# Layer-1 routing with the router columns stationary, in a two-layer mixture-of-experts kernel

### Which function is being tuned?

```python
x = x + _L0_ffn_ref(_L0_cond_ref(x, fside, fside, L0_w, L0_u, cond), router_scale, gate_w, gate_up, down, scale)
x = x + _L1_ffn_ref(_L1_cond_ref(x, fside, fside, L1_w, L1_u, cond), L1_Wg, w1, w2)
# cond: sigmoid(x) * (num / max(den, 1e-8)) * (0.8 + 0.2 * tf), with num, den two scans over the 512 steps
# layer 1's ffn, C = 640 rows for each expert:
    probs = jax.nn.softmax(xr @ Wg, axis=-1)          # 2048 x 512 by 512 x 8
    gate_vals, expert_idx = jax.lax.top_k(probs, K)   # K = 2
    flat_e = expert_idx.reshape(-1)
    oh = jax.nn.one_hot(flat_e, E, dtype=jnp.int32)
    pos = jnp.sum((jnp.cumsum(oh, axis=0) - 1) * oh, axis=1)
    kept = pos < C
    ...
    h = jax.nn.relu(jnp.einsum('ecd,edf->ecf', dispatched, w1))
    expert_out = jnp.einsum('ecf,efd->ecd', h, w2)
```

### What does the change do?

- The x1 tiles are loaded once the last addition to `out` has landed, without waiting for the other engines at `end_d`; all 16 ratio tiles are loaded in layer 0. The sigmoid's table is loaded ahead of that barrier.
- Sigmoids are in place, four tiles ahead of the loop.
- Logits: the router's columns (128 x 8) are stationary, and two tiles of turned rows (256 columns) move. The 8 x 256 result is copied to SBUF by ScalarE and turned back by TensorE.
- The first half's `place` and `one_hots` run on VectorE behind the loop; the second half's one-hots read their row of numbers from PSUM (`ROWC`).
- The token weights `prob` are made ahead of the second half's `token_terms`; the sum of exponentials stands before the one-hots.
- The zeroing of five banks moves ahead of the gathered rows' low parts, and expert 0's first hidden product begins with rows 0 to 383 and takes the others afterwards.

```diff
--- before.py
+++ after.py
@@ -53,7 +53,9 @@
 
 
 
-ROUTE_A, ROUTE_B = NT // 2 + 2, NT // 2 + 5
+ROUTE_A, ROUTE_B = NT // 2 + 3, NT // 2 + 5
+AHEAD = 4
+PAIR = 2 * P
 ROUTE = ((0, 0, NT), (1, 0, NT // 2), (1, NT // 2, NT))
 
 
@@ -169,7 +171,8 @@
             cA[n] = at(a_at, "A_" + n, [P, deep, T], F32)
             a_at += 2 * deep
         diag = at(a_at, "diag", [P, NQ, P], F32)
-        hT1 = at(104, "hT1", [P, 2, KD, P], F32)
+        hT1 = at(104, "hT1", [P, 2, KD, PAIR], F32)
+        lts = at(96, "lts", [P, 2, PAIR], F32)
         sqj = at(a_at + 8, "sqj", [P, D], F32)
         dec0 = at(a_at + 10, "dec0", [P, B, KD], F32)
 
@@ -199,8 +202,7 @@
         rtb = at(d_at + 110, "rtb", [P, TB, P], F32)
 
         xin = [at(64 + 2 * i, f"xin{i}", [P, D], F32) for i in range(8)]
-        rin = [at(172 + 2 * i, f"rin{i}", [P, D], F32) for i in range(8)]
-        sgx = [at(100 + 2 * i, f"sgx{i}", [P, D], F32) for i in range(2)]
+        rin = [at((172 if i < 8 else 108.125) + 2 * i, f"rin{i}", [P, D], F32) for i in range(NT)]
 
 
         def tables(kb, l):
@@ -238,6 +240,8 @@
 
             return (bank[4] if j < 3 * TB else bank[6]) if l == 0 else (bank[4] if j < NT // 2 else bank[7])
 
+        LT = [bank[1], bank[6]]
+        ROWC = bank[3][:, 0:P]
         IDXB = [bank[6][:, 128:128 + 2 * NG], bank[0][:, 0:2 * NG]]
 
         GP, UP, TX, TA, YD, TRD = bank[0], bank[1], bank[2], bank[3], bank[4], bank[5]
@@ -304,8 +308,9 @@
         c_dd, c_dv, c_s1, c_s2, c_den = (sem("D_" + n) for n in ("dd", "dv", "s1", "s2", "den"))
         c_num, c_rat, c_tr, c_rt, c_out = (sem("D_" + n) for n in ("num", "rat", "tr", "rt", "ratio_stored"))
         e_x = [sem(f"E_x1_in{i}") for i in range(8)]
-        e_r = [sem(f"E_ratio_in{i}") for i in range(8)]
+        e_r = [sem(f"E_ratio_in{i}") for i in range(2)]
         e_sg, e_h = sem("E_sigmoid"), sem("E_h")
+        s_lt, s_lte = sem("logits_by_expert"), sem("logits_by_expert_copied")
 
         f_xg = [sem(f"F_rows_in{i}") for i in range(NTX)]
         f_w = [sem(f"F_weights_in{i}") for i in range(2)]
@@ -452,14 +457,17 @@
 
             def load_ratio(j):
                 b0 = j // TB * KD
-                sp.dma_start(rin[j % 8][:, :].rearrange("p (c f) -> p c f", c=KD),
-                             ratio_d[b0:b0 + KD, :, j % TB, :].rearrange("c p f -> p c f")).then_inc(e_r[j % 8], 16)
+                sp.dma_start(rin[j][:, :].rearrange("p (c f) -> p c f", c=KD),
+                             ratio_d[b0:b0 + KD, :, j % TB, :].rearrange("c p f -> p c f")).then_inc(e_r[j // 8], 16)
 
             sp.wait_ge(c_out, 16 * NQ)
             for j in range(8):
                 load_ratio(j)
-            stage_ended(sp, end_d)
-
+            sp.wait_ge(d_lgu, NG)
+            for j in range(8, NT):
+                load_ratio(j)
+            sp.drain().then_inc(end_d, 1)
+            sp.wait_ge(d_yo, 16 * NG)
 
             def load_x1(j):
                 sp.dma_start(xin[j % 8][:, :], out[j * P:(j + 1) * P, :]).then_inc(e_x[j % 8], 16)
@@ -476,7 +484,6 @@
                 sp.dma_start(hbuf[1][j * P:(j + 1) * P, 0:D], h_rows[:, j, :]).then_inc(s_hs[1], 16)
                 if j + 8 < NT:
                     load_x1(j + 8)
-                    load_ratio(j + 8)
                 if j == NT - 8:
                     load_w(0, 0, 0)
                 if j == NT - 6:
@@ -693,10 +700,10 @@
             shifted(1, 0, NT // 2)
             lo_w(w1c, f_wh1, f_wl1, 0, 0)
             shifted(2, NT // 2, NT)
-            token_terms(2)
             pl.wait_ge(s_ex, 7)
             g.tensor_tensor(prob[:, :, :], ex9[:, :, 0:E], rsm[:, :].unsqueeze(2).to_broadcast([P, NT, E]), ALU.mult)\
              .then_inc(s_cw, 1)
+            token_terms(2)
             lo_w(w2c, f_wh2, f_wl2, 0, 0)
             pl.wait_ge(s_hs[1], 16 * NT)
             pl.wait_ge(s_cws[1], 16)
@@ -744,7 +751,15 @@
             def route_tile(j):
 
                 act.wait_ge(s_ht, j + 1)
-                s.activation(hT1[:, j % 2, :, :], quad(HTB[j % 2]), ACT.Copy).then_inc(s_hte, 1)
+                static_wait(act, s_lt, j // 2 - 1)
+                s.activation(hT1[:, j // 2 % 2, :, j % 2 * P:(j % 2 + 1) * P], quad(HTB[j % 2]), ACT.Copy)\
+                 .then_inc(s_hte, 1)
+
+            def by_expert(b):
+
+                act.wait_ge(s_lt, b + 1)
+                static_wait(act, s_lg, NQ + 2 * b - 2)
+                s.activation(lts[0:E, b % 2, :], LT[b % 2][0:E, 0:PAIR], ACT.Copy).then_inc(s_lte, 1)
 
             def exps(q):
                 p, ct = q % 2, q % KD
@@ -905,17 +920,23 @@
                 stage_d(i, False, True)
             stage_d(NQ + 3, False, False, False)
             store_y(NG - 1, 1)
+            s.preload_act_table_set("sigmoid_and_others")
             stage_ended(act, end_d)
 
 
+            def sigmoid_x1(j):
+                act.wait_ge(e_x[j % 8], 16 * (j // 8 + 1))
+                s.activation(xin[j % 8][:, :], xin[j % 8][:, :], ACT.Sigmoid).then_inc(e_sg, 1)
+
+            for j in range(AHEAD):
+                sigmoid_x1(j)
             for j in range(NT):
-                act.wait_ge(e_x[j % 8], 16 * (j // 8 + 1))
-                if j >= 2:
-                    act.wait_ge(e_h, j - 1)
-                s.activation(sgx[j % 2][:, :], xin[j % 8][:, :], ACT.Sigmoid).then_inc(e_sg, 1)
-                if j >= 1:
-                    route_tile(j - 1)
-            route_tile(NT - 1)
+                if j + AHEAD < NT:
+                    sigmoid_x1(j + AHEAD)
+                route_tile(j)
+                if j >= 3 and j % 2 == 1:
+                    by_expert((j - 3) // 2)
+            by_expert(NT // 2 - 1)
 
 
             def hi_w(half_of, wh_sem, c, p, n_in):
@@ -996,13 +1017,23 @@
                 static_wait(pe, s_hte, j - 1)
                 turn_rows(HTB[j % 2], lambda k: h_rows[:, j, k * P:(k + 1) * P]).then_inc(s_ht, 1)
 
-            def logits(j):
-                pe.wait_ge(s_hte, j + 1)
-                LG = logits_of(1, j)
+            def logits(b):
+
+                pe.wait_ge(s_hte, 2 * b + 2)
+                static_wait(pe, s_lte, b - 1)
                 for k in range(KD):
-                    last = m.matmul(LG[:, j * E:(j + 1) * E], hT1[:, j % 2, k, :], gate[1][:, k, :],
+                    last = m.matmul(LT[b % 2][0:E, 0:PAIR], gate[1][:, k, :], hT1[:, b % 2, k, :],
                                     start=(k == 0), stop=(k == KD - 1))
-                last.then_inc(s_lg, 1)
+                last.then_inc(s_lt, 1)
+
+            def logits_rows(b):
+
+                pe.wait_ge(s_lte, b + 1)
+                for i in range(2):
+                    j = 2 * b + i
+                    last = m.transpose(logits_of(1, j)[:, j * E:(j + 1) * E], lts[0:E, b % 2, i * P:(i + 1) * P],
+                                       ident[0:E, 0:E])
+                last.then_inc(s_lg, 2)
 
             pe.wait_ge(s_const, 17)
             pe.wait_ge(s_vset, 18)
@@ -1158,13 +1189,15 @@
             stage_ended(pe, end_d)
 
 
-            for j in range(NT + 1):
+            for j in range(NT + 2):
                 if j < NT:
                     pe.wait_ge(e_h, j + 1)
                     turn_h(j)
-                if j >= 1:
-                    logits(j - 1)
-                if j == ROUTE_B - 2:
+                if j % 2 == 0 and j >= 2:
+                    logits(j // 2 - 1)
+                if j % 2 == 1 and j >= 3:
+                    logits_rows((j - 3) // 2)
+                if j == ROUTE_B:
                     ranks(1)
             slot_tokens(1)
             ranks(2)
@@ -1271,9 +1304,20 @@
             counts0 = row_counts(0)
             for st in range(NTX):
                 turn_xg(st, st, 1, TXS[st % 2], st - 1)
-            pe.wait_ge(f_xl, NTX)
-            pe.wait_ge(f_wl1, 1)
-            hidden1(0, 0, 0, 0, *counts0)
+
+            def hidden_first(four, five, not_four):
+
+                pe.wait_ge(f_wl1, 1)
+                hidden_part(bank[5], 0, 0, 0, 0, W3)
+                pe.wait_ge(f_xl, NTX)
+                with pe.If(five):
+                    hidden_part(bank[6], 0, 0, 0, W3, WB)
+                with pe.If(four):
+                    hidden_part(bank[5][:, W3:W4], 0, 0, 0, W3, P)
+                m.matmul(bank[6][0:1, 511:512], ident[:, 0:1], ident[:, 0:1], start=False, stop=False,
+                         skip_group_check=True).then_inc(f_h, 1)
+
+            hidden_first(*counts0)
 
             def stage_f(e, g, last, now, after):
                 G, ep = 4 * e + g, e % 2
@@ -1490,8 +1534,7 @@
                 link(v.tensor_scalar(moref[:, 2, :], moref[:, 0, :], -1.0, 1.0, ALU.mult, ALU.add))
                 v.tensor_copy(more[:, :, :], moref[:, :, :]).then_inc(s_more, 1)
 
-            def one_hots(n):
-
+            def one_hots(n, row=iota_c):
 
                 l, j0, j1 = ROUTE[n]
                 js, nj = slice(j0, j1), j1 - j0
@@ -1503,11 +1546,11 @@
```

(23 more changed lines are left out.)

### Where does the old version spend its time?

The page is one execution under the profiler, slowest core; times in us unless marked ns, Lnnn a source line. Parts: engine busy times, 40 slices in busy tenths (PEclk is TensorE's granted clock), DMA queues, the critical chain, the costliest instruction groups (busy, mean ns, idle before and its releaser), DMA issues.

```text
span 1472.4 us, 21952 instructions
## 1 busy us (share of the span) xinstructions
PE 1284.4 (87%) x6063; PEld 1042.4 (71%) x6064; DVE 668.9 (45%) x1185; ACT 560.9 (38%) x1021; POOL 821.6 (56%) x589
## 2 busy tenths in 40 slices
PE   3998289898988889584999999999899999999993
PEld 1444267777767667483998998787788878788882
DVE  4998668788887783154112212213131221312220
ACT  6655433434334344231223323434353333433441
POOL 6995556677675665125333633745657465464562
PEclk9999599999999999655999999999999999999996
DMA  7553434555646663663212421534435243352332
GB/s 237 161 183 117 155 78 113 159 137 150 173 110 186 178 194 90 192 226 102 88 57 86 123 93 68 141 121 131 118 131 148 105 133 111 111 154 95 108 100 36
DMA packets 67898, 191.28 MB, mean 130 GB/s; under 512 B 10928, under 2 KB 19120, under 8 KB 57520
## 3 DMA queue, kind: packets, MB, share of 16 engines
q1 hardware_dynamic: 47600, 143.86, 28.3%
q0 software_dynamic: 17920, 42.28, 15.1%
q10 hardware_dynamic: 2304, 4.20, 0.7%
HBM read 253.34 MB, written 47.06 MB: 204 GB/s over the span
## 4 chain that ended last, share of the span: by engine, by line
PE 56%; POOL 12%; issue 11%; DMA 10%; DVE 6%; ACT 3%; DVEq 1%; POOLq 1%; ACTq 0%; SPq 0%
PE bank L1183 21%; PE bank L1253 21%; PE bank L1104 8%; DMA out<-yo,idx 4%; PE bank L991 4%; DMA rgu<-gu 3%; DMA out<-yb,idx 2%; POOL A_ek L538 2%; POOL A_e L544 2%; PE bank L1003 1%; POOL A_ekv L541 1%; POOL wcl L689 1%; POOL A_t L554 1%; POOL wdn L638 1%; PE bank L1106 1%
## 5 line engine op out<-in xcount | busy, mean ns | idle before, releaser
L689 POOL TENSOR_TENSOR wcl<-wrw,wch 128x1024 fp32r<-128x1024 f32 x128 | 320.2, 2512 | 303.0 <-ACT wch L924 302.9
L1699 DVE SCALAR_TENSOR_TENSOR htl<-bank,hth 128x512 fp32r<-128x512 f32 (+1 forms) x256 | 130.8, 553 | 511.9 <-ACT hth L948 511.9
L948 ACT ACTIVATE hth<-bank 128x512 fp32r<-128x512 f32 (+1 forms) x256 | 111.8, 489 | 440.3 <-PE bank L1183 435.1
L1183 PE MATMUL bank<-XTh,wch 128*128 128x512 f32 (+2 forms) x640 | 226.7, 354 | 16.7 <-POOL wcl L689 8.5
L1183 PE MATMUL bank<-XTh,wcl 128*128 128x512 f32 (+2 forms) x640 | 223.2, 349 | 0.0
L1183 PE MATMUL bank<-XTl,wch 128*128 128x512 f32 (+2 forms) x640 | 222.8, 348 | 0.0
L1253 PE MATMUL bank<-wch,hth 128*128 128x512 f32 x500 | 197.7, 395 | 7.3 <-DVE bank L1723 4.4
L1253 PE MATMUL bank<-wch,htl 128*128 128x512 f32 x500 | 196.6, 393 | 0.0
L1253 PE MATMUL bank<-wcl,hth 128*128 128x512 f32 x500 | 196.2, 392 | 0.0
L1104 PE MATMUL bank<-wgu,xth 128*128 x592 | 171.0, 411 | 17.0 <-issue 10.0
L1183 PEld LDWEIGHTS bank<-XTh,wch 128*128 128x128 f32 x640 | 121.6, 190 | 36.1 <-issue 21.9
(11 more groups left out here) (235 smaller groups left out, 2083.0 us busy)
## 6 DMA issues: line engine op xcount, KB each, us to landing
rgu<-gu SPq DMA_DIRECT2D x42, 2048.0 KB
wrw<-wc SPq DMA_DIRECT2D x64, 1024.0 KB, 4.8
rdn<-dn SPq DMA_DIRECT2D x41, 1024.0 KB
A_kT<-fs_t SPq DMA_DIRECT2D x16, 256.0 KB, 3.3
sgT<-x_t SPq DMA_DIRECT2D x4, 1024.0 KB, 7.2
ek_d<-A_ek SPq DMA_DIRECT2D x16, 256.0 KB, 2.6
eu_d<-A_e SPq DMA_DIRECT2D x16, 256.0 KB, 2.8
hbuf<-h_rows SPq DMA_DIRECT2D x4, 1024.0 KB, 9.5
```

Source lines behind the costliest of these rows:

```text
L689: g.tensor_tensor(half_of(wcl, p), half_of(wrw, p), half_of(wch, p).bitcast(F32), ALU.subtract)\
L948: s.activation(hth[p][:, c:c + n], banks[h][:, 0:n], ACT.Relu).then_inc(f_hh, 1)
L1183: last = m.matmul(bank_[:, 0:n], w1c(w, wp)[:, k, sub * P:(sub + 1) * P], a[:, xp, k, c:c + n], start=(k == 0 and i == 0), stop=(k == KD - ...
L1699: v.scalar_tensor_tensor(htl[p][:, c:c + n], banks[h][:, 0:n], 0.0, hth[p][:, c:c + n].bitcast(F32), ALU.max, ALU.subtract).then_inc(f_hl, 1)
```

### How long did it take before?

| | |
|---|---|
| median of 3 runs | 1469.52 us (1467.31 to 1471.83) |
| profiled execution, its own time | 1474.13 us |
| its span | 1472.4 us, 21952 instructions |
| PE, TensorE matmul | 1284.4 us busy (87%) |
| PEld, TensorE weight load | 1042.4 us (71%) |
| DVE, VectorE | 668.9 us (45%) |
| ACT, ScalarE | 560.9 us (38%) |
| POOL, GpSimd | 821.6 us (56%) |
| mean granted TensorE clock | 0.931 of full speed |

### Did it help?

Change in run time: -0.6%.

The changed kernel takes 1462.06 us (median; 1456.31 to 1468.29), the kernel before 1470.03 us in the same comparison: ratio 0.994, 95% interval 0.9925 to 0.9954, 8 us less. The profiled execution took 1465.84 us, its span is 1464.1 us against 1472.4 us.

What follows compares the result with a forecast made beforehand. Between the layers TensorE was taken to set the pace, at half clock though 98% busy. Start 4, loop 6.5 and behind the loop 2.5 us summed to 13 us less, so 1457 us, range 1451 to 1470.

Steps and rivals of the forecast that it cites:

- The start: From layer 0's last addition into the loop: GpSimd's drain (3.63 us) and the table load (1.28 us) leave the path, 4 us less.
- The clock in the loop: Loop between the layers: with 256 moving columns TensorE's clock comes back from 0.50 one or two pairs into the loop.
- The feared way to the other side: Loop: copies leave gaps, clock stays at half, 8 pairs take 51 us; with late placing 1475 us; slower 0.07.
- The loop: 16 tiles between the layers: 36 us against 43, with two slow pairs at 6.4 us; 6 to 7 us less.
- A full-clock pair: Two tiles in the loop: 0.4 + 1.7 + 0.4 us and some 1.4 us of waiting and turning back, 3.9 us instead of 4.9.
- The stall of 3 us in the old loop: Loop of the kernel before: VectorE's one-hots make a stall of 3 us within its 43 us.
- Behind the loop: Weights stored before the token terms, first hidden product begun on three tiles' rows: 2 to 3 us less, net of placing.
- the sum: Whole kernel: start 4, loop 6.5 and behind the loop 2.5 make 13 us less, so 1457 us.

### Why was the prediction right in direction and too large?

**The outcome.** The change makes the kernel 8.0 us faster, 1462.06 us (ratio 0.994, 0.9925 to 0.9954); forecast were 13 us and 1457 us, with 1451 to 1470 as the range. Its main cause is the start and the order of the work between the layers, and not the new form of the logits, as far as whole times show: with the old form put back and everything else as changed, the kernel takes 1463.9 us (ratio 0.9932, 0.9906 to 0.9957, four executions), the same gain within the measurement. The early start alone, in the old kernel, gives more than half of the gain (ratio 0.9969, 0.9949 to 0.9989, 4.6 us). The new form alone in the old kernel makes it slower, 1476.3 us (1.0034, 1.0019 to 1.005).

**The start: forecast 4 us, measured 3.98 us, by another path than was forecast.** The forecast was that GpSimd's drain behind its last addition, 3.63 us, and the load of the sigmoid's table, 1.28 us, both leave the path. These two would give 4.9 us. The size was right: done alone in the old kernel the early start gave 3.99 us in the trace. The mechanism was half right, for the drain stayed. In the changed kernel the first sigmoid still waits for it (11.37 us of idle time that the drain ended), 8.44 us after the issue of the last addition. What left the path is the landing of x1, 2.75 us, which now lies beneath the drain, and the table load, 1.28 us: together 4.03 us. The Trainium skill, ScalarE: Activation LUTs, "What ACT_TABLE_LOAD costs", gives about 1283 ns for the load itself; the traces show 1.28 us.

**The clock in the loop: right.** The forecast was that router columns as weights with 256 columns of data moving would bring TensorE's granted clock from 0.50 to full speed within one or two pairs of tiles. It rose between the first and the second pair: the eight passes of a pair's logits took 3.41 us, then 1.82 us. In the same order with the old form (128 columns of weights for 8 moving) it stayed at 0.50 for 36 us, though the profile calls TensorE busy for 98% of them. What raised it here is thus the form, together with the pairing of tiles that comes with it; no run parts the two. The feared way to the other side, that the gaps for ScalarE's copies would keep the clock at half, did not come: TensorE waited 0.94 us in each pair, and the clock stayed full. TensorE: Matmul & The Clock Gate in the Trainium skill, "What's actually happening", says that the moment at which the clock rises varies from run to run. The traces agree, if on kernels that differ elsewhere: with the second half's ratios loaded in the loop again, the same matmuls had the full clock already in the first pair (1.88 us for its eight passes), and in layer 1's first product the rise came some 2 us after the start in the changed kernel, some 4 us in the kernel before, and some 6 us in the kernel with the early start alone.

**The loop: forecast 6.5 us, measured 6.12 us, from other sizes.** That the sum is near is luck, for two misses cancel. Only one pair was slow instead of two. A full-clock pair took 4.23 us instead of 3.9 us: four transposes took 0.60 us and not 0.4 us, and the eight passes 1.82 us and not 1.7 us. The 0.4 us came from a misread row. The old logits' 1.71 us is the time of eight passes by themselves; in the stream of the loop they take 1.51 us and the four transposes 0.95 us, not 0.75 us. Split by the kernel with the old form, 2.1 us come from the order (the one-hots no longer stand before tile 14) and 4.0 us from the form. The two don't add: the form alone gave a loop of 46.4 us against 43.1 us, and with the one-hots put back into the changed kernel it took 46.8 us against 37.0 us. There TensorE stood 6.09 us, and the next pair ran at half clock again. In the old kernel with the new form alone the clock fell too, behind a stop of only 1.33 us. The stall of 3 us in the old loop was the right thing to see, but its size depends on the clock around it: 2.93 us at half clock in the kernel before, 2.59 us with the new form alone, where the clock had already fallen, and 6.09 us where it was full.

**Behind the loop: forecast 2 to 3 us, measured 2.9 us.** The first hidden product began 1.6 us sooner after the first transpose of the gathered rows (6.42 us against 8.00 us). The clock's earlier return gave 0.7 us more; this part is not steady, as the stretch of the first two hidden products took 10.30 to 13.60 us over the eight traces, by when the clock came back. Between the logits and the gathered rows only 0.60 us were won. The gather is issued 2.07 us sooner after the logits, but takes 5.5 us to land instead of 4.1 us: a load of 1 MB of weights now goes out 0.05 us after it (667.30 us and 667.25 us), where it had a lead of 1.4 us (that this is the reason was not isolated: 5.5 us go with the first order and 4.1 us with the second in all eight traces). And a conversion of 16 elements on VectorE took 1.74 us instead of 0.17 us. No run isolates the steps of this part from one another.

**The step that failed: the sum ended at the first products of layer 1 and began behind layer 0.** Between these points the trace shows 12.98 us, almost what was forecast, and 12.7 us in a second trace of the same kernel. The rest was taken as unchanged. Two things lie there.
- The eight ratio tiles loaded at the end of layer 0 share the DMA engines with the last additions to `out`, each of which waits for the one before (from 602 to 606 us the DMA share is 1.11 in the changed kernel and 0.22 in the kernel before). With the loads the issues of the last two lie 7.45 to 8.91 us apart, without them 6.63 to 6.71 us: 1.4 us in the mean. With the loads back in the loop the first of the two landed after 4.36 us instead of 5.68 us, and the loop took 35.3 us, no longer than with them early (1.5 us of that lead is the clock, which came back sooner in that trace).
- From the first product of the second kind to the end the five traces with the new form take 773.6 to 774.9 us, the three with the old form 771.2 to 772.8 us, 2.6 us less in the mean. The two groups nearly touch, and each kernel but the changed one has a single trace. The difference does not arise at once: for the first 336 us of this part ScalarE's copies of the hidden rows lie within 0.17 us of each other in all eight traces, and only then do they part, in steps that fall at different places. One part of it shows in the rows: behind these 336 us TensorE's waits for the low parts of the weights, which GpSimd makes, add up to 8.2 to 8.5 us in the three traces with the old form and to 8.6 to 11.1 us in the five with the new one, 1.2 us more in the mean. Why they are longer, and where the rest comes from, stays open: the code there is the same and the granted clock 0.99 in all eight, and no run isolates it.

With the old logits in the new order the two parts pull against each other: the trace loses 6.4 us up to the first product of the second kind and has 2.9 us less behind it. That goes some of the way to why its whole time shows no loss; the rest is not accounted for.

13.0 - 1.4 - 2.6 = 9.0 us, near the 8.0 us of the first comparison and the 10.7 us of the second (1471.29 to 1460.64). The last 1 to 2 us are within what medians of such runs move: layer 0's last addition was issued at 596 to 606 us in the eight traces, and 2.07 us of the 2.88 us by which the changed kernel was late there were present at 578.91 us (before: 576.84 us), ahead of the new loads.

### What carries over to other kernels?

In this loop, 128 columns of weights for 8 moving ones left TensorE at half clock while it looked 98% busy, and swapping the operands brought the full clock back. Read the granted clock beside the busy share. The swap was lost again where TensorE stopped for another engine (1.33 us in one kernel, 6.09 us in another), so move such stops out of the loop first and measure that alone. Price what you move earlier at its new place: loads put beside the last additions of layer 0 lengthened that chain of DMAs, each of which waits for the one before, by 1.4 us. Where two waits stand one behind the other, as the drain and the landing of x1 did at the start, see which of them an earlier issue takes away: here the landing, 2.75 us, and not the drain. A sum over one stretch is a forecast for that stretch; check the others in the trace before giving it as the kernel's.

### What did the runs show of the hardware that was not expected?

A small operation of VectorE waited for a whole one of GpSimd. The timeline of the changed kernel, VectorE and GpSimd behind the loop (CAST is the conversion, TENSOR_TENSOR on POOL the subtraction):

```profile
654.81 2.33 POOL L696 TENSOR_TENSOR wcl<-wrw,wch 128x1024 fp32r<-128x1024 f32 x1
...
655.24 0.16 DVE L1459 FIND_INDEX8 tix<-top,lgs 128x8 uint32<-128x8 f32 x1
655.43 1.74 DVE L1465 CAST tixf<-tix 128x16 f32<-128x16 uint32 x1
657.21 0.36 DVE L1467 TENSOR_TENSOR oh<-iota_e,tixf 128x64 f32<-128x64 f32 x2
```

GpSimd's subtraction ends at 657.14 us, the conversion at 657.17 us; before, the same conversion took 0.175 us both times. With the old logits in the new order it took 1.82 us. FIND_INDEX8, during the same subtraction, took its usual 0.16 us. The Trainium skill, SBUF — State Buffer, "Who interferes with whom", says that a cast of VectorE can use a port pair that it shares with GpSimd, and that who comes second waits for the whole instruction of the first; the trace agrees.

The other direction shows in the one-hots: while VectorE compared two operands from SBUF (650.75 us, 1.74 us for one in the kernel before), GpSimd's token terms took 1.70 us each; with the row of numbers in PSUM they took 0.72 us, and VectorE's comparisons 2.34 us for two instead of 3.40 us. The same page says that an operation of VectorE with two SBUF inputs contends with GpSimd's reads; the trace agrees.
